# Two graph layers on one core: the 64 edge features are split once, in the first layer's loop, VectorE takes whole blocks in the second layer, and windows cover 32 nodes

## The chip, the cores and the metric

One Trainium2 chip, one of its cores. Five engines work side by side, each through its own list of instructions: TensorE (PE in the profile; PEld is its loading of weights), VectorE (DVE), ScalarE (ACT), GpSimd (POOL) and SyncE (SP), which here only issues DMAs. They wait for each other through semaphores. The metric is the device time of one execution in microseconds (us), the median of the runs.

## The reference

There are 625 nodes with 256 features and 20,625 edges sorted by their target node (two directions of 10,000 random pairs, and a loop on each node). Each edge has 256 features for the first layer and 64 for the second.

```python
# layer 0
e   = relu(edge_attr_256 @ We1 + be1) @ We2 + be2          # 256 -> 512 -> 256, per edge
msg = relu(x[src] + e)
out = mlp2((1 + eps) * x + segment_sum(msg, dst), Wn1, bn1, Wn2, bn2)   # per node
x1  = layernorm(x + out)
# layer 1
ei   = concat([x1[src], edge_attr_64])                     # 320 wide, per edge
core = relu(ei @ W1 + b1) @ W2 + b2
gate = sigmoid(ei @ Wg + bg)
agg  = segment_sum(gate * core, dst)
out  = layernorm(agg + x1) * gamma + beta
return layernorm(x1 + out)
```

## The kernel before

**Numbers.** A product in fp32 is made of products of "fp32r" words: each operand v is split in a rounded part hi = round(v), which ScalarE writes with a Copy, and a rest lo = v - hi, which a subtraction makes; then hi·hi + hi·lo + lo·hi are summed in PSUM. Messages are cut into three bf16 parts before the sum over edges: the upper half of the word itself, the upper half of the rest `rf`, and `low`, what is left.

**Blocks.** Edges go through both layers in 41 blocks of 512 (four tiles of 128 edges; the last block has two tiles). Every buffer of a block exists twice, q = b % 2. All five engines run the same chain of steps, written by hand: in step b TensorE starts block b and finishes blocks b-1 and b-2. Most steps run in a loop of two steps (`run_steps`); what is between two engines is a semaphore.

**Layer 0, step b.** SyncE loads the 256 features of a block (`load0`), ScalarE makes `xh` (`hi`, L384), GpSimd `xl` (`lo`, L313), TensorE does 24 products of 512 columns (`h_mm`, L539), ScalarE and VectorE evacuate and split them (L406, L409, L845), TensorE does 48 products of 256 columns for block b-1 (`z_mm`, L555), VectorE adds the gathered rows of x (L854), ScalarE applies relu (L415), VectorE makes the rest and `low` (L862, L870). GpSimd also issues the four gathers of a block (`gather`, L304).

**The sum over edges** (`scatter`, L523) takes for each of the four tiles and each half of the 256 features the three bf16 parts as weights (128x128) and a one-hot matrix as the moving operand, which has a column for each node of a window: 24 products of 64 columns. The window begins at the first target node of the block. VectorE makes the one-hot matrix (L810) and adds the window to `acc` (L831). A flag made at the start says whether the edges of every block fall in their window; if not, a general path with `NWIN` windows per block runs in both layers. With the given inputs the short path runs.

**Layer 1, step b.** SyncE loads the 64 edge features of a block twice, to rows 0-63 and 64-127 (`load1`, L242 and L243). ScalarE makes `xh` of the 128 rows (L384), GpSimd `xl` (L313). The weights `wp` hold the hi part on rows 0-63 and the lo part on rows 64-127. TensorE: `th_mm` (L673 transposes the gathered rows into PSUM, L679 adds xh·wp and xl·wp on top, 512 columns each, for two halves k), `u_mm` (L694, the gate, eight products of 256 columns), `c_tile` for the four tiles of block b-1 (L708, 7 products each), `scatter` of block b-2 (L523). ScalarE: `rh` twice (L479), `hi`, `gates` (L471). VectorE: `rl` twice (L985), two `gate_sum` (L976), two `m1` (gate times core, L996; the first needs tiles 0 and 1 of `c_tile`, the second tiles 2 and 3), the one-hot, `rest` twice, `add_window`, and `part2`, which makes `low` of tiles 0 and 1, and in the next step of tile 2. `low` of tile 3 is made by GpSimd (`part2_last`, L346). GpSimd also gathers the rows of block b+1 from a table of node products (L304): four indirect DMAs of 128 rows of 2 KB, which may start when the `gate_sum` of two blocks earlier has read the buffer.

## Time and profile before

| | |
|---|---|
| three runs | 882.26, 883.0, 882.84 us; median 882.84 us |
| profiled execution | 883.08 us, its span 881.3 us |
| PE / PEld busy | 835.2 us (95%) / 760.3 us (86%) |
| VectorE busy | 637.5 us (72%) |
| GpSimd busy | 523.2 us (59%) |
| ScalarE busy | 421.9 us (48%) |
| DMA, mean | 118 GB/s; in layer 1 182 GB/s |

The span has three stretches: layer 0 (to about 515 us), the node stage, and layer 1's edges (from about 557 to 858 us), followed by the end of the sums and the layer norms. A row of a timeline gives the start and the length of an instruction; matmuls are pipelined, so a product of 256 columns shows 0.28 us though the next one starts 0.12 us later. How dense an engine is is read from start to start, and from the idle time that a row gives in brackets.

### The profile page before, as it was taken

The page shows a single profiled execution, that of the slowest core. Times are in us where ns is not written, and L with a number is a line of the kernel's source. Part 1 is how long each engine was busy: PE and PEld are TensorE (multiplying, and loading weights), DVE is VectorE, ACT ScalarE, POOL GpSimd, SP SyncE. Part 2 cuts the span into 40 slices and gives each one's busy share as a digit, 9 for nine tenths or more (in the row PEclk, how much of TensorE's full clock was granted, in tenths as well). Part 3 has the DMA queues.
Part 4 walks back from the last instruction along what each step waited for, and adds up shares of the span by engine and source line. Part 5 has one row for each costly group of instructions (what it writes and reads, how often), then busy time and mean ns, then how long its engine had stood idle before and what let it go on. Part 6 is the DMA issues. An engine that isn't in the chain of part 4 may idle for free.

```text
span 881.3 us, 19951 instructions
## 1 busy us (share of the span) xinstructions
PE 835.2 (95%) x7118; PEld 760.3 (86%) x7118; DVE 637.5 (72%) x1082; ACT 421.9 (48%) x651; POOL 523.2 (59%) x459
## 2 busy tenths in 40 slices
PE   6999999999999999999999989799999999999981
PEld 5799988899988999888999976699999999899981
DVE  4486667666677666767667655189989989899884
ACT  4465566655656556565566432143333334343321
POOL 3675556555565555565555301588888888788830
PEclk9899999999999999999999999799999999999996
DMA  4842333222332223322232201566666666666610
GB/s 153 269 139 73 96 95 95 83 64 91 95 95 83 71 83 95 95 90 83 65 95 60 61 4 46 142 197 190 186 181 180 182 187 192 179 193 183 178 35 31
DMA packets 45707, 103.94 MB, mean 118 GB/s; under 512 B 7981, under 2 KB 13593, under 8 KB 45674
## 3 DMA queue, kind: packets, MB, share of 16 engines
q0 software_dynamic: 20864, 63.89, 24.9%
q1 hardware_dynamic: 24378, 39.62, 14.8%
q8 instruction: 18, 0.29, 0.1%
q14 instruction: 15, 0.12, 0.0%
q10 hardware_dynamic: 432, 0.00, 0.0%
HBM read 100.93 MB, written 2.56 MB: 117 GB/s over the span
## 4 chain that ended last, share of the span: by engine, by line
PE 63%; POOL 19%; issue 11%; DMA 3%; DVE 2%; SPq 0%; ACT 0%; ACTq 0%; POOLq 0%; DVEq 0%
PE bank L539 26%; PE bank L555 26%; POOL xg L304 15%; PE bank L523 4%; POOL low L346 2%; POOL xl L313 2%; PE bank L708 1%; DMA be2b<-in_be 1%; DMA xg<-ptab,src_all 1%; PE bank L574 1%; PE bank L640 1%; PE bank L611 1%; DMA ptab<-mf_gate 1%; PE bank L673 1%; PE bank L679 1%
## 5 line engine op out<-in xcount | busy, mean ns | idle before, releaser
L313 POOL TENSOR_TENSOR xl<-raw,xh 128x1024 fp32r<-128x1024 f32 (+2 forms) x81 | 147.5, 1821 | 174.4 <-ACT xh L384 174.4
L304 POOL DMA_INDIRECT xg<-xtab,src_all x162 | 178.4, 1101 | 63.7 <-issue 39.9
L304 POOL DMA_INDIRECT xg<-ptab,src_all x162 | 165.1, 1019 | 54.5 <-issue 44.1
L555 PE MATMUL bank<-we_h,hh 128*128 128x256 f32 x648 | 181.2, 280 | 0.0
L555 PE MATMUL bank<-we_l,hh 128*128 128x256 f32 x648 | 181.0, 279 | 0.0
L555 PE MATMUL bank<-we_h,hl 128*128 128x256 f32 x648 | 180.9, 279 | 0.0
L845 DVE TENSOR_TENSOR hl<-hf,hh 128x512 fp32r<-128x512 f32 (+1 forms) x164 | 114.1, 698 | 76.1 <-ACT hf L409 75.4
L870 DVE TENSOR_TENSOR low<-rf 128x512 bf16<-128x512 f32 (+1 forms) x162 | 150.8, 932 | 0.1
L539 PE MATMUL bank<-xh,we_h 128*128 128x512 f32 (+1 forms) x328 | 134.4, 410 | 8.5 <-issue 6.4
L479 ACT ACTIVATE hh<-bank 128x512 fp32r<-128x512 f32 (+1 forms) x82 | 48.6, 593 | 194.4 <-PE bank L679 194.4
L406 ACT ACTIVATE hh<-bank,be1c 128x512 fp32r<-128x512 f32 (+1 forms) x164 | 112.1, 684 | 50.4 <-PE bank L539 36.3
L862 DVE TENSOR_TENSOR rf<-mf_gate 128x512 f32<-128x512 f32 x162 | 111.0, 686 | 28.6 <-ACT mf_gate L415 28.6
L539 PE MATMUL bank<-xl,we_h 128*128 128x512 f32 (+1 forms) x328 | 130.3, 397 | 0.0
L539 PE MATMUL bank<-xh,we_l 128*128 128x512 f32 (+1 forms) x328 | 130.1, 397 | 0.0
L555 PEld LDWEIGHTS bank<-we_h,hh 128*128 128x128 f32 x648 | 121.6, 188 | 1.8
L555 PEld LDWEIGHTS bank<-we_l,hh 128*128 128x128 f32 x648 | 121.5, 188 | 1.8
L555 PEld LDWEIGHTS bank<-we_h,hl 128*128 128x128 f32 x648 | 121.5, 188 | 0.0
L415 ACT ACTIVATE mf_gate<-mf_gate 128x512 f32<-128x512 f32 x81 | 51.2, 633 | 146.4 <-DVE mf_gate L854 146.4
L409 ACT ACTIVATE hf<-bank,be1c 128x512 f32<-128x512 f32 (+1 forms) x164 | 111.0, 677 | 4.8 <-DVE hl L845 4.8
L854 DVE TENSOR_TENSOR mf_gate<-bank,xg 128x512 f32<-128x512 f32 x81 | 56.0, 691 | 49.4 <-PE bank L555 47.6
L708 PE MATMUL bank<-w_l,hh 128*128 128x256 f32 x324 | 90.8, 280 | 0.0
L708 PE MATMUL bank<-w_h,hh 128*128 128x256 f32 x324 | 90.7, 280 | 0.0
(120 smaller groups left out, 1769.8 us busy)
## 6 DMA issues: line engine op xcount, KB each, us to landing
raw<-in_efT SPq DMA_DIRECT2D x40, 512.0 KB, 3.9
raw<-in_eaT SPq DMA_DIRECT2D x80, 128.0 KB
xg<-xtab,src_all POOLq DMA_INDIRECT x162, 3.2
xg<-ptab,src_all POOLq DMA_INDIRECT x162
ptab<-mf_gate SPq DMA_DIRECT2D x5, 250.0 KB
wn<-in_Wn SPq DMA_DIRECT2D x2, 512.0 KB
xn<-in_x SPq DMA_DIRECT2D x1, 625.0 KB
xtab<-yn SPq DMA_DIRECT2D x1, 625.0 KB
```

The costliest lines, as they stand in the source:

```text
L304: nc.gpsimd.indirect_dma_start(xg[:, q, t, 0:width], None, table, bass.IndirectOffsetOnAxis(ap=src_all[:, b * TPB + t:b * TPB + t + 1].bit ...
L313: nc.gpsimd.tensor_tensor(xl[:, q, 0:n, 0:e], raw[:, q, 0:n, 0:e], xh[:, q, 0:n, 0:e].bitcast(F32), ALU.subtract).then_inc(L[k]["lo_done"], 1)
L406: nc.scalar.activation(hh[:, q, m, 0:e], bank[m][:, 0:e], ACT.Relu, bias=be1c[:, m:m + 1])
L409: nc.scalar.activation(hf[:, m % 2, 0:e], bank[m][:, 0:e], ACT.Relu, bias=be1c[:, m:m + 1]).then_inc(L[0]["h_evac"], 1)
L415: nc.scalar.activation(mf[:, q, tiles, :], mf[:, q, tiles, :], ACT.Relu).then_inc(L[0]["relu_done"], 1)
L539: mm = nc.tensor.matmul(bank[m][:, 0:e], we1[w][:, k, m * P:(m + 1) * P], v[:, q, k, 0:e], start=(n == 0), stop=(n == len(passes) - 1))
L555: mm = nc.tensor.matmul(bank[4 + c][:, (t % 2) * D:(t % 2 + 1) * D], v[:, q, k, t * P:(t + 1) * P], we2[w][:, k, :], start=(n == 0), stop= ...
L708: mm = nc.tensor.matmul(bank[4 + c][:, (t % 2) * D:(t % 2 + 1) * D], lhs, rhs, start=(n == 0), stop=(n == len(passes) - 1))
L845: nc.vector.tensor_tensor(hl[:, q, m, 0:e], hf[:, m % 2, 0:e], hh[:, q, m, 0:e].bitcast(F32), ALU.subtract).then_inc(L[0]["hl_done"], 1)
L854: nc.vector.tensor_tensor(mf[:, q, 2 * c:2 * c + 2, :], bank[4 + c][:, :].rearrange("p (t d) -> p t d", t=2), xg[:, q, 2 * c:2 * c + 2, 0: ...
L862: nc.vector.tensor_tensor(rf[:, q, tiles, :], m, upper(m), ALU.subtract).then_inc(L[k]["rest_done"], 1)
L870: nc.vector.tensor_tensor(low[:, q, tiles, :], rf[:, q, tiles, :], upper(rf[:, q, tiles, :]), ALU.subtract).then_inc(L[k]["mp2_done"], 1)
```

## The change

Three edits.

1. **Edge features split in layer 0's loop.** While layer 0 runs, SyncE loads half a block of the 64 edge features on each half of the rows (`er`, 128 rows of 256), ScalarE writes the hi part (`attr_hi`), GpSimd the lo part (`attr_lo`), and SyncE stores both in device memory (`eparts`). In layer 1 one load brings hi on rows 0-63 and lo on rows 64-127 straight into `xh`. ScalarE's `hi` and GpSimd's `lo` are gone from layer 1. The products of a block stay as many: `xh` (hi and lo) times `wp_hi` (the hi weights on all rows), and `xh` times `wp`, which now is the lo weights on all rows.
2. **VectorE on whole blocks in layer 1.** `gate_sum`, `rest` and `low` are one instruction of 128x1024 each; the two PSUM banks of the gate become one tensor. `low` of the last tile goes from GpSimd to VectorE. `low1(b-2)` now stands behind the first `m1` of step b, and TensorE's `scatter(b-2)` waits for it alone.
3. **`WIN` is 32**: one-hot, window sum and the moving operand of `scatter` are half as wide.

```diff
-WIN = 64
+WIN = 32
@@ SyncE
+            def load_attr(b, half, q):
+                if at_least(b, 2):
+                    sp.wait_ge(e_lo, b - 1)
+                w = tiles_of(b) * P // 2
+                for h in range(2):
+                    sp.dma_start(er[h * DE:(h + 1) * DE, q, 0:w], eaT[:, bass.ds(b * BLK + h * w, w)]).then_inc(e_loaded[q], 16)
+            def store_attr(b, half, q):
+                sp.wait_ge(e_lo, b + 1)
+                w = tiles_of(b) * P // 2
+                for h in range(2):
+                    sp.dma_start(eparts[:, :, bass.ds(b * BLK + h * w, w)].rearrange("n f e -> f n e"),
+                                 ex[h * DE:(h + 1) * DE, q, :, 0:w].bitcast(F32)).then_inc(e_stored[q], 16)
+            def step0(b, half, q):
+                if inside(b):
+                    load0(b, half, q)
+                if inside(b - 2):
+                    load_attr(b - 2, half - 1, q)
+                if inside(b - 4):
+                    store_attr(b - 4, half - 2, q)
...
             load0(2, 1, 0)
             load0(3, 1, 1)
+            load_attr(0, 0, 0)
+            load_attr(1, 0, 1)
@@ GpSimd
             def step0(b, half, q):
                 gather(0, b, xtab, D)
+                attr_lo(b, q)
                 if not isinstance(b, int) or b + 2 < NBLK:
-                    lo(0, b + 2, q, KD)
+                    lo(b + 2, q)
...
-            for b in range(NBLK + 2):
-                step1(b, b // 2, b % 2)
+            for b in range(1, NBLK):
+                gather(1, b, ptab, 2 * D)
@@ ScalarE
                 if inside(b - 1):
                     relu(b - 1, 1 - q, 0)
+                if inside(b):
+                    attr_hi(b, half, q)
                 if not isinstance(b, int) or b + 2 < NBLK:
-                    hi(0, b + 2, half + 1, q, KD)
+                    hi(b + 2, half + 1, q)
...
-                if not isinstance(b, int) or b + 1 < NBLK:
-                    hi(1, b + 1, half + (q == 1), 1 - q, 1)
@@ TensorE
-                pe.wait_ge(S["mp2_done"], 2 * b + pairs_of(b))
-                if k == 1:
-                    pe.wait_ge(S["mp2_pool"], b + 1)
+                pe.wait_ge(S["mp2_done"], 2 * b + pairs_of(b) if k == 0 else b + 1)
@@ VectorE, layer 1, step b
                     if inside(b):
                         rl(b, q, 0)
-                    if inside(b - 2) and pairs_of(b - 2) == 2:
-                        part2(1, b - 2, q, 1)
-                    if inside(b):
                         rl(b, q, 1)
-                        gate_sum(b, half, q, 0)
-                        if pairs_of(b) == 2:
-                            gate_sum(b, half, q, 1)
+                        gate_sum(b, half, q)
                     if inside(b - 1):
                         m1(b - 1, 1 - q, 0)
-                        if pairs_of(b - 1) == 2:
-                            m1(b - 1, 1 - q, 1)
-                        if not gen:
-                            one_hot(1, b - 1, 1 - q, gen)
-                        rest(1, b - 1, 1 - q, 0)
+                    if inside(b - 2):
+                        low1(b - 2, q)
+                    if inside(b - 1) and not gen:
+                        one_hot(1, b - 1, 1 - q, gen)
                     if inside(b - 3) and not gen:
                         add_window(1, b - 3, 1 - q, gen)
                     if inside(b - 1):
                         if pairs_of(b - 1) == 2:
-                            rest(1, b - 1, 1 - q, 1)
-                        part2(1, b - 1, 1 - q, 0)
+                            m1(b - 1, 1 - q, 1)
+                        rest1(b - 1, 1 - q)
```

VectorE in layer 1, the program of one step before (`hl` is `rl`, `mf_gate<-bank,xg` is `gate_sum`, `mf_gate<-bank,mf_gate` is `m1`, `rf` the rest):

```order
L985 SCALAR_TENSOR_TENSOR hl<-bank,hh 128x512 [waits z_mm_l1,rh_done_l1]
L870 TENSOR_TENSOR low<-rf 128x256 [waits rest_done_l1]
L985 SCALAR_TENSOR_TENSOR hl<-bank,hh 128x512 [waits z_mm_l1,rh_done_l1]
L976 TENSOR_TENSOR mf_gate<-bank,xg 128x512 [waits gathered_l1_0,u_mm_l1]
L976 TENSOR_TENSOR mf_gate<-bank,xg 128x512 [waits u_mm_l1]
L996 TENSOR_TENSOR mf_gate<-bank,mf_gate 128x512 [waits summed_l1,gate_done_l1,z_mm_l1]
L996 TENSOR_TENSOR mf_gate<-bank,mf_gate 128x512 [waits gate_done_l1,z_mm_l1]
L810 TENSOR_TENSOR onehot<-iota,dst_r 128x256 [waits summed_l1]
L862 TENSOR_TENSOR rf<-mf_gate 128x512 [waits m_done_l1]
```

And now, the same step:

```order
L1018 SCALAR_TENSOR_TENSOR hl<-bank,hh 128x512 [waits z_mm_l1,rh_done_l1] x2
L997 TENSOR_TENSOR mf_gate<-u_banks,xg 128x1024 [waits gathered_l1_0,u_mm_l1]
L1029 TENSOR_TENSOR mf_gate<-bank,mf_gate 128x512 [waits summed_l1,gate_done_l1,z_mm_l1]
L1010 TENSOR_TENSOR low<-rf 128x1024 [waits rest_done_l1]
L834 TENSOR_TENSOR onehot<-iota,dst_r 128x128 [waits summed_l1]
L845 TENSOR_LOAD first_i
L845 ISA x2
L855 ISA [waits acc_done_l1,summed_l1]
L855 TENSOR_TENSOR acc<-acc,bank 128x2x32
L1029 TENSOR_TENSOR mf_gate<-bank,mf_gate 128x512 [waits gate_done_l1,z_mm_l1]
L1004 TENSOR_TENSOR rf<-mf_gate 128x1024 [waits m_done_l1]
```

The `low` of the block two steps back was finished ahead of `gate_sum`; it now stands behind the first `m1`.

GpSimd in layer 1 before, two blocks:

```order
L304 DMA xg<-ptab,src_all 128x512 [waits h_mm_l1,gate_in_l1]
L304 DMA xg<-ptab,src_all 128x512 x3
L346 TENSOR_TENSOR low<-rf 128x256 [waits summed_l1,rest_done_l1]
L313 TENSOR_TENSOR xl<-raw,xh 128x512 [waits hi_done_l1]
L304 DMA xg<-ptab,src_all 128x512 [waits h_mm_l1,gate_in_l1]
L304 DMA xg<-ptab,src_all 128x512 x3
```

And now, three blocks:

```order
L340 DMA xg<-ptab,src_all 128x512 [waits h_mm_l1,gate_in_l1]
L340 DMA xg<-ptab,src_all 128x512 x3
L340 DMA xg<-ptab,src_all 128x512 [waits h_mm_l1,gate_in_l1]
L340 DMA xg<-ptab,src_all 128x512 x3
L340 DMA xg<-ptab,src_all 128x512 [waits h_mm_l1,gate_in_l1]
```

Only the gathers are left there; in layer 0 GpSimd's step has one instruction more, between the gathers and the `lo` of block b+2:

```order
L340 DMA xg<-xtab,src_all 128x256 [waits m_done_l0]
L340 DMA xg<-xtab,src_all 128x256 x3
L356 TENSOR_TENSOR ex<-er,ex 128x256 [waits e_hi]
L349 TENSOR_TENSOR xl<-raw,xh 128x1024 [waits hi_done_l0]
L340 DMA xg<-xtab,src_all 128x256 [waits m_done_l0]
```

## Rows read from the trace of the kernel before

**Rows 1.** The windows view: layer 0's steady stretch, then layer 1's; busy time per engine.
```profile
49.00:499.00 450.00, 449.50 (x3569) 405.47 (x3565) 312.55 (x448) 269.73 (x409) 251.30 (x186) 1.00 0.28 85
577.00:845.57 268.57, 263.36 (x2736) 250.15 (x2737) 242.94 (x454) 100.99 (x152) 223.89 (x225) 1.00 0.63 182
```

**Rows 2.** Timeline of GpSimd, one step of layer 1: start, length, what.
```profile
703.26 0.96 POOL L304 DMA_INDIRECT xg<-ptab,src_all  x1 [0.16 <-issue]
...
708.22 0.63 POOL L346 TENSOR_TENSOR low<-rf 128x256 bf16<-128x256 f32 x1
708.79 1.30 POOL L313 TENSOR_TENSOR xl<-raw,xh 128x512 fp32r<-128x512 f32 x1
710.25 0.96 POOL L304 DMA_INDIRECT xg<-ptab,src_all  x1 [0.16 <-issue]
```

**Rows 3.** Timeline of TensorE, the same step of layer 1.
```profile
704.14 0.65 PE L673 MATMUL bank<-ident,xg 128*128 128x128 f32 x4 [0.36 <-DMA xg<-ptab,src_all]
...
708.52 0.28 PE L708 MATMUL bank<-w_h,hl 128*128 128x256 f32 x1
708.64 0.28 PE L708 MATMUL bank<-b2r,ones_r 128*128 128x256 f32 x1
...
710.29 0.20 PE L523 MATMUL bank<-onehot,mf_gate 128*128 128x64 bf16 x1
...
711.10 0.65 PE L673 MATMUL bank<-ident,xg 128*128 128x128 f32 x4
```

**Rows 4.** Timelines of VectorE and ScalarE, the same step of layer 1.
```profile
704.04 0.68 DVE L862 TENSOR_TENSOR rf<-mf_gate 128x512 f32<-128x512 f32 x1
704.64 0.28 DVE L831 TENSOR_TENSOR acc<-acc,bank 128x128 f32 x1
...
706.24 0.60 ACT L479 ACTIVATE hh<-bank 128x512 fp32r<-128x512 f32 x1 [0.34 <-PE bank L679]
706.64 0.42 DVE L870 TENSOR_TENSOR low<-rf 128x256 bf16<-128x256 f32 x1
706.97 0.68 DVE L985 SCALAR_TENSOR_TENSOR hl<-bank,hh 128x512 fp32r<-128x512 f32 x1
...
708.84 0.69 DVE L996 TENSOR_TENSOR mf_gate<-bank,mf_gate 128x512 f32<-128x512 f32 x1
710.49 0.69 DVE L996 TENSOR_TENSOR mf_gate<-bank,mf_gate 128x512 f32<-128x512 f32 x1 [0.95 <-PE bank L708]
```

**Rows 5.** Groups by line and shape: busy us, mean ns of one.
```profile
L788 DVE TENSOR_TENSOR we_l<-we_raw,we_h 128x1024 fp32r<-128x1024 f32 x1 | 1.2, 1203 | 0.0
L313 POOL TENSOR_TENSOR xl<-raw,xh 128x256 fp32r<-128x256 f32 x1 | 0.7, 745 | 0.3 <-ACT xh L384 0.3
```

**Rows 6.** End of layer 1, TensorE and VectorE: a sum that waits for `low`.
```profile
851.00 0.36 PE L708 MATMUL bank<-b2r,ones_r 128*128 128x256 f32 x1
...
852.83 1.44 DVE L870 TENSOR_TENSOR low<-rf 128x512 bf16<-128x512 f32 x2
854.32 0.20 PE L523 MATMUL bank<-onehot,mf_gate 128*128 128x64 bf16 x1 [1.42 <-DVE low L870]
```

**Rows 7.** Timeline of TensorE in layer 0: one scatter, and where the next block starts.
```profile
303.46 0.20 PE L523 MATMUL bank<-onehot,mf_gate 128*128 128x64 bf16 x1
...
304.14 0.19 PE L523 MATMUL bank<-onehot,low 128*128 128x64 bf16 x1
304.17 0.48 PE L539 MATMUL bank<-xh,we_h 128*128 128x512 f32 x1
```

**Rows 8.** Start of layer 0: ScalarE, GpSimd, TensorE, SyncE.
```profile
28.79 1.06 ACT L384 ACTIVATE xh<-raw 128x1024 fp32r<-128x1024 f32 x1 [6.81 <-DMA raw<-in_efT]
33.08 2.38 POOL L313 TENSOR_TENSOR xl<-raw,xh 128x1024 fp32r<-128x1024 f32 x1
35.57 0.69 PE L539 MATMUL bank<-xh,we_h 128*128 128x512 f32 x1 [1.85 <-issue]
22.40 1.50 SPq L257 DMA_DIRECT2D w_raw<-in_W  x1
```

More of the change, by code:

```diff
@@ L202, in gnn_two_layers @@
                "oh_done", "acc_done", "u_mm", "rh_done", "rl_done",
-               "gate_in", "gate_done", "mp2_pool", "summed", "all_summed")} for k in range(2)]
+               "gate_in", "gate_done", "summed", "all_summed")} for k in range(2)]
+        e_loaded, e_stored, e_hi, e_lo = two("e_loaded"), two("e_stored"), sem("e_hi"), sem("e_lo")
         loaded = [two("loaded_l0_"), two("loaded_l1_")]
@@ L273, in _ @@
             sp.dma_start(beta_b[:, :], beta.partition_broadcast(P)).then_inc(s_nodew, 16)
-            run_steps(sp, load0, NBLK - 1, first=4)
+            run_steps(sp, step0, NBLK + 3, first=4)
+            sp.wait_ge(e_stored[0], 32 * ((NBLK + 1) // 2))
+            sp.wait_ge(e_stored[1], 32 * (NBLK // 2))
             load1(0, 0, 0)
@@ L714, in step @@
                     if not at_least(b, 1):
-                        u_mm(b, q)
+                        u_mm(b, half, q)
                         th_mm(b, half, q)
@@ L718, in step @@
                         th_mm(b, half, q)
-                        u_mm(b, q)
+                        u_mm(b, half, q)
                     if inside(b - 1):
@@ L876, in step @@
                     if second:
-                        rest(0, b - 2, q, 1)
+                        rest0(b - 2, q, 1)
                     if inside(b):
```

145 lines of the change are left out of this document (74 added, 71 removed).

## The prediction

> **What bounds the kernel now.** I read the windows view first, for the two edge stretches, then the timelines of a single step, then the groups by shape for prices. In layer 0 TensorE is busy 449.50 of 450.00 us, every other engine 70% or less [rows 1]: TensorE alone sets the pace, and only what shortens TensorE's own list can shorten this layer.
>
> In layer 1 three engines are near the limit: of 268.57 us PE is busy 263.36, VectorE 242.94, GpSimd 223.89, and the issue gaps between GpSimd's gathers come on top [rows 1]. The stretch holds 38 steps (it begins at a transpose of block 2 and ends at that of block 40), so a step is 268.57 / 38 = 7.07 us. GpSimd's step has no hole: four gathers from 703.26 on, `low` at 708.22, `xl`, and the next gather at 710.25, 6.99 us later [rows 2]. TensorE's list takes a little less, and waits for a gather's DMA in some steps: at 704.14 it had stood still 0.36 us [rows 3]. Its own next step, without a hole, is 711.10 - 704.14 = 6.96 us, and with the shorter way from the sum to the next block (below) 6.86 [rows 3, 7]. So GpSimd paces layer 1, TensorE is 0.1 to 0.2 us behind, and VectorE stands still 0.95 us in this step, waiting for the second half of the core product [rows 4].
>
> **GpSimd in layer 1: freed.** It loses `low` (0.63) and `xl` (1.30) per block and keeps 5 us of gathers [rows 2]. A gather may start when `gate_sum` of two blocks before is over. With that at 4.6 us after a step's start (worked out below), 5.0 us of issues and the 2.9 us from the last issue's end (708.2, where `low` starts) to the transposes at 711.10 that use it [rows 2, 3], the rows are there at 12.5 us, against two steps of 7.1 or more, 14.2. The DMA wait disappears. What comes next late is TensorE's own list, or what it waits for.
>
> **VectorE in layer 1: a shorter list in a new order.** Start to start a 128x512 instruction costs 0.60 us (704.04 to 704.64, the window's row behind it) and a 128x256 one 0.33 (706.64 to 706.97) [rows 4], so 1024 elements cost about 1.13 before the next starts; its result is there after the 1.20 us that 128x1024 took [rows 5]. The step is rl 2 x 0.60, gate 1.13, m1 2 x 0.60, low 1.13, rest 1.13, and one-hot and window at half size about 0.2 and 0.15: 6.1 us. VectorE does not set the pace.
>
> But the order matters. In step b TensorE runs th, u, four tiles of c(b-1), then the sum of block b-2. Take a step's start, 704.14, as zero. The last product of tiles 0 and 1 starts at 708.52 and lasts 0.28; the first m1 starts at 708.84, that is 4.70 [rows 3, 4]. Nothing moves this: `gate_sum` is done by then, since ScalarE's second rh ends at 706.84, which lets rl start at about 2.75, and one rl and the gate end at 2.75 + 0.60 + 1.20 = 4.55. Behind m1 stands `low1(b-2)`: it starts at 4.70 + 0.60 = 5.30 and ends at 6.50. TensorE takes 0.05 to start after it (852.83 + 1.44 = 854.27, then 854.32) [rows 6], so the sum of b-2 starts at 6.55. TensorE's list is there at 710.29 - 704.14 = 6.15 [rows 3]. Before, `low` of tile 2 was ready at 2.9 and GpSimd's at 4.7, and a sum never waited inside the loop. **A new wait of 0.40 us a step** takes the place of the DMA wait. From the sum's start to the next block was 0.81 in this step and 0.71 in others [rows 3, 7]; they alternate, so 0.76. The step becomes 6.55 + 0.76 = 7.31 less what the sum gains (s). Against 7.07 that is +0.24 x 38 = **+9.2 us** for s = 0. VectorE behind it: one-hot, window, second m1 at 6.8 (it could start at 6.35), rest until 8.5; the next rl may start at 7.31 + 1.8. It holds nobody.
>
> **The sum at 32 columns (s).** The 24 products start 0.68 / 23 = 29.6 ns apart [rows 7]. No row has bf16 products of 32 columns, so s is bounded. If columns set the spacing it halves: s = 24 x 14.8 ns = 0.355 us. If the weights or the issue set it, s = 0. Four transposes of 128 columns take 0.65 us, the last some 0.28 like every row here, so they start 0.12 us apart, and the 256-column products too (708.52 to 708.64) [rows 3]: half the columns, no faster. That row is the nearest, though its words are fp32, so I stay near the unchanged end and take s = 0.06 (27 ns apart). The sum runs 41 times in layer 0, where each 0.01 us is on the path, and 39 times in layer 1: 80 x 0.06 = **-4.8 us**, with ends 0 and -28.4.
>
> The Trainium skill speaks against a halving: "TensorE: Matmul & The Clock Gate", section "Wait — 56ns, not 53.3ns?", says that the start-to-start of matmuls never drops below about 25 ns however few columns they have. The 29.6 ns of the rows at 64 columns does not contradict it. By that rule this term would be -8.8 us.
>
> **Layer 0: work added beside TensorE.** Per block ScalarE gets a Copy of 128x256 (about 0.4), GpSimd a subtraction of 128x256, 0.745 [rows 5], SyncE four DMA issues. ScalarE is busy 269.73 and GpSimd 251.30 of 450 us, 60% and 56%; 37 blocks add 15 and 28 us to them [rows 1]. `xl` of block b+2 is made ten microseconds before TensorE wants it. Cost 0 in the steady part. If that cover failed, 0.4 to 0.75 us a block, 16 to 30 us. The traffic adds 128 KB in and 256 KB out a block to 85 GB/s (DMA share 0.28), which leaves room.
>
> **Layer 0's start: +0.75.** TensorE's block 2 waits for `xl`, 33.08 + 2.38 = 35.46, start 35.57 [rows 8]. `attr_lo(0)` now stands ahead of it on GpSimd: 0.745 more. On ScalarE `attr_hi(0)` stands ahead of `hi(2)` and waits for a load that is queued behind two loads of 512 KB; `hi(2)` already waited 6.81 us for its own, until 28.79. The new load, issued where the 22.40 row is now, may land some 3 us later, and `hi(2)` would end at 32.7, before GpSimd's gathers end at 33.08. Bounds: 0 (if the PE wait there is something else) to 3.
>
> **End of layer 1: +0.75.** The sum of block 39 waits for low1(39), which now stands behind the m1 of block 40: m1 0.60 and low 1.20 after the last product of c(40) (851.00, 14 products of 0.12, then 0.2: 852.9) give 854.7 [rows 6], plus the late sum before it, so 855.1 against 854.32 [rows 6].
>
> The node stage loses a small cast (0.4) off the path: 0. One load of 128 rows in place of two of 64 rows moves the same bytes, off the path: 0.
>
> **Sum.** 9.2 - 4.8 + 0.75 + 0.75 = +5.9. On the profiled execution's 883.08 us that makes 889.0; the median of the runs is 0.24 lower, so **888.7 us**. With s = 0 it is 893.5.
>
> **The rivals.**
> 1. *A floor a little under the row.* The products get closer than 27 ns and then stick: at a sixth under the 29.6 ns of [rows 7], s = 0.12 - 0.01 = 0.11, the term is -8.8 and the time 884.7 us, on the edge of what a measurement can tell. Against it: each product also loads 128x128 weights, which may go no faster than the 29.6 ns seen. This is where the page's 25 ns would put it.
> 2. *Columns set the spacing* (the other side). 24 sums at half spacing take 0.355 off each step, on the path in layer 0: 10.7 - 28.4 = -17.7, 865 us. For it: 64 columns at 2.4 GHz, which is the granted clock here (1.00), are 26.7 ns, near 29.6. It decides above s = 0.155, that is under 23 ns. Against: the transposes.
> 3. *No new wait.* If `low1` does not come late (m1 starts earlier than I read, or the block of 1024 is done sooner), TensorE runs without a hole: 6.86 + 0.05 - 0.06 = 6.85 a step, -0.22 x 38 = -8.4, -2.5 in layer 0, +1: 873 us. For it: both waits of GpSimd are really gone, and 0.40 is a small margin. Against: both terms of the chain, 0.60 and 1.20, are measured.
> 4. *Layer 0 pays.* If `attr_lo` holds GpSimd long enough that VectorE's `low`, slow beside GpSimd in this layer, delays TensorE, 0.35 a block: +14, 903 us. Against: VectorE has 137 us free in 450.
> 5. *A block spans more than 32 nodes* and the general path runs with 20 windows a block: 512 edges at 33 a node are 16 nodes, and 32 would need half the density. Over 20 x 0.6 us a block and layer, far beyond 1500 us.
>
> **How the numbers follow.** Forecast 0.50, rival 1 0.25, rival 2 0.08, rival 3 0.09, rival 4 0.07, rival 5 0.01. A change within 0.2% (881.1 to 884.6 us) can't be told from none. Rivals 2 and 3 are faster: with a small share of 1, 0.17. Rival 1 sits at the edge and gives most of "same", 0.19. The rest, 0.64, is slower. The range 881 to 895 takes in the forecast from s = 0 to 0.11 with about 1.5 us either way, and leaves out rivals 2 to 5; the mass inside is about 0.78.
>
> **What will show it.** In the profile after: a wait of the sum L545's products for VectorE's low L1010, about 0.4 us, in each step of layer 1, and m1 starting 4.7 us into the step; no wait for the gathers; steps of 7.2 to 7.3 us; first products of successive steps of layer 0 shorter apart by s; the 24 products 25 to 30 ns apart. I am wrong if there are steps under 7.0 us, if the sums stand 15 ns apart, or if TensorE waits in layer 0's steady part.

## The result, and the profile after

The changed kernel took 893.07 us (median of 5 runs, 889.48 to 895.37) against 883.0 us for the kernel before (5 runs, 882.26 to 884.77): a ratio of 1.0108, with a 95% interval of 1.0089 to 1.0127. It is slower by about 1.1%; 888.7 us had been forecast. The profiled execution took 894.34 us, its span is 892.1 us, so it lies 1.3 us above the median.

First the windows view of after, over the same 37 steps of each layer (columns as in [rows 1]: window, length, busy time of PE, PEld, VectorE, ScalarE, GpSimd with counts, granted clock, DMA share, GB/s):

```profile
48.90:495.90 447.00, 445.03 (x3560) 401.28 (x3556) 314.18 (x447) 281.23 (x446) 287.49 (x224) 1.00 0.40 119
583.85:855.60 271.75, 257.50 (x2671) 239.55 (x2667) 240.18 (x334) 79.35 (x111) 181.72 (x145) 1.00 0.62 175
```

Layer 0 is still TensorE's: 445.03 of 447.00 us busy. In layer 1 every engine has room now: TensorE is busy for 257.50 of 271.75 us, VectorE for 240.18, GpSimd for 181.72. Before, TensorE's share there was 98% [rows 1]; now it is 95%. A stretch in which the busiest engine became less busy and the time longer has a new wait. The waits view of TensorE and GpSimd over the same window names it (engine, line, releaser; us in total, times, longest):

```profile
POOL xg L340 <- DVE mf_gate L997: 47.1, 35, 2.2
...
PE bank L547 <- DVE low L1010: 12.8, 37, 0.4
...
PE bank L697 <- DMA xg<-ptab,src_all: 0.9, 2, 0.8
```

In every one of 37 steps the sum (L547) waits for VectorE's `low` (L1010); TensorE stands idle 0.35 us there on the average. The wait for the gathered rows, which before stood here with this row,

```profile
PE bank L673 <- DMA xg<-ptab,src_all: 6.0, 12, 1.2
```

is all but gone. GpSimd, which had no hole before [rows 2], now stands still 47.1 us for `gate_sum`.

Where the 10.8 us of span went, by the start of the same product in both traces:

| stretch | before | after | difference | forecast |
|---|---|---|---|---|
| start to first product of block 3, layer 0 | 49.16 | 48.91 | -0.25 | +0.75 |
| 37 steps of layer 0 | 449.28 | 446.98 | -2.30 | -2.2 |
| block 40 of layer 0 to first transpose of layer 1 | 64.54 | 65.36 | +0.82 | about 0 |
| transposes of blocks 0 to 2 | 14.02 | 13.94 | -0.08 | about 0 |
| block 2 to 3, layer 1 | 6.83 | 8.66 | +1.83 | +0.2 |
| 37 steps of layer 1 | 261.74 | 271.75 | +10.01 | +6.6 |
| block 40's transpose to last sum | 12.22 | 12.97 | +0.75 | +0.75 |
| rest of the span | 23.51 | 23.53 | +0.02 | 0 |

A step of layer 1 takes 271.75 / 37 = 7.345 us after 261.74 / 37 = 7.074 before. One such step, VectorE first (start, length, what, idle before it):

```profile
594.35 1.21 DVE L997 TENSOR_TENSOR mf_gate<-u_banks,xg 128x1024 f32<-128x1024 f32 x1
595.71 0.69 DVE L1029 TENSOR_TENSOR mf_gate<-bank,mf_gate 128x512 f32<-128x512 f32 x1
596.32 1.21 DVE L1010 TENSOR_TENSOR low<-rf 128x1024 bf16<-128x1024 f32 x1
...
597.78 0.68 DVE L1029 TENSOR_TENSOR mf_gate<-bank,mf_gate 128x512 f32<-128x512 f32 x1
598.50 1.23 DVE L1004 TENSOR_TENSOR rf<-mf_gate 128x1024 f32<-128x1024 f32 x1
```

and TensorE: its first transpose, the last product ahead of the sum, the first and last product of the sum, the next step's transpose.

```profile
591.03 0.64 PE L697 MATMUL bank<-ident,xg 128*128 128x128 f32 x4
...
597.04 0.28 PE L732 MATMUL bank<-w_h,hl 128*128 128x256 f32 x1
597.59 0.19 PE L547 MATMUL bank<-onehot,mf_gate 128*128 128x32 bf16 x1 [0.27 <-DVE low L1010]
...
598.18 0.18 PE L547 MATMUL bank<-onehot,low 128*128 128x32 bf16 x1
598.29 0.65 PE L697 MATMUL bank<-ident,xg 128*128 128x128 f32 x4
```

The first `m1` starts at 595.71, which is 4.68 us into the step. `low` starts 0.61 later, ends at 597.53, and the sum starts 0.06 after that, 6.56 into the step. TensorE's own list ended some 0.3 us earlier. Before, the sum started 6.15 into the step of [rows 3], and 6.09 to 6.15 in all others.

### The profile page after: what moved, and what is told of

It is laid out like the page before. It is cut to its first block, busy times and chain, and to the rows that moved or that the text cites. A ratio compares the mean times of both kernels' runs of the same rounds, so it can differ in the third digit from the quotient of the medians.

```text
span 892.1 us, 20154 instructions
## 1 busy us (share of the span) xinstructions
PE 832.3 (93%) x7118; PEld 752.9 (84%) x7118; DVE 641.5 (72%) x961; ACT 413.6 (46%) x651; POOL 518.2 (58%) x418
## 4 chain that ended last, share of the span: by engine, by line
PE 79%; DVE 7%; DMA 5%; issue 4%; POOL 2%; DVEq 2%; ACT 1%; SPq 0%; ACTq 0%; POOLq 0%
PE bank L579 25%; PE bank L563 13%; PE u_banks L563 12%; PE bank L732 7%; PE bank L547 6%; PE bank L697 5%; DVE low L1010 4%; PE bank L701 2%; PE bank L703 2%; DMA xg<-ptab,src_all 2%; PE u_banks L718 2%; PE u_banks L719 2%; POOL xg L340 2%; DVEq L845 2%; PE bank L598 1%
## 5 line engine op out<-in xcount | busy, mean ns | idle before, releaser
L340 POOL DMA_INDIRECT xg<-ptab,src_all x162 | 199.5, 1231 | 104.6 <-DVE mf_gate L997 50.8
L892 DVE TENSOR_TENSOR low<-rf 128x512 bf16<-128x512 f32 x81 | 112.8, 1393 | 0.1
L356 POOL TENSOR_TENSOR ex<-er,ex 128x256 fp32r<-128x256 f32 (+1 forms) x41 | 38.0, 926 | 123.7 <-ACT ex L413 123.6
L349 POOL TENSOR_TENSOR xl<-raw,xh 128x1024 fp32r<-128x1024 f32 (+1 forms) x40 | 95.0, 2374 | 6.9 <-ACT xh L405 6.6
L732 PE MATMUL bank<-w_h,hl 128*128 128x256 f32 x324 | 90.3, 279 | 0.0
L1018 DVE SCALAR_TENSOR_TENSOR hl<-bank,hh 128x512 fp32r<-128x512 f32 (+1 forms) x82 | 56.1, 685 | 46.1 <-ACT hh L507 45.2
L886 DVE TENSOR_TENSOR rf<-mf_gate 128x512 f32<-128x512 f32 x81 | 59.4, 733 | 29.6 <-ACT mf_gate L443 29.6
L563 PE MATMUL bank<-xh,we_h 128*128 128x512 f32 (+1 forms) x164 | 69.3, 423 | 11.0 <-issue 4.1
L434 ACT ACTIVATE hh<-bank,be1c 128x512 fp32r<-128x512 f32 (+1 forms) x82 | 56.1, 684 | 37.5 <-PE bank L563 33.3
```

The source lines that it names most:

```text
L340: nc.gpsimd.indirect_dma_start(xg[:, q, t, 0:width], None, table, bass.IndirectOffsetOnAxis(ap=src_all[:, b * TPB + t:b * TPB + t + 1].bit ...
L349: nc.gpsimd.tensor_tensor(xl[:, q, :, 0:e], raw[:, q, :, 0:e], xh[:, q, :, 0:e].bitcast(F32), ALU.subtract).then_inc(L[0]["lo_done"], 1)
L434: nc.scalar.activation(hh[:, q, m, 0:e], bank[m][:, 0:e], ACT.Relu, bias=be1c[:, m:m + 1])
L563: mm = nc.tensor.matmul(bank[m][:, 0:e], we1[w][:, k, m * P:(m + 1) * P], v[:, q, k, 0:e], start=(n == 0), stop=(n == len(passes) - 1))
L732: mm = nc.tensor.matmul(bank[4 + c][:, (t % 2) * D:(t % 2 + 1) * D], lhs, rhs, start=(n == 0), stop=(n == len(passes) - 1))
L886: nc.vector.tensor_tensor(rf[:, q, tiles, :], m, upper(m), ALU.subtract).then_inc(L[0]["rest_done"], 1)
```

## The experiments

The runs of each group shared a chip with the kernel before, whose medians there were 882.1 to 882.5 us. The short diffs are against the changed kernel unless the text says otherwise. One question per group: what costs the time, what paces layer 1 if that is taken away, and what the 32 columns are worth.

### Which edit loses

**Edit 2 alone** (VectorE on whole blocks and `low1` behind the first `m1`; features as before, sums at 64 columns):

```diff
-WIN = 32
+WIN = 64
-            def load_attr(b, half, q):
-            def store_attr(b, half, q):
...
+                sp.dma_start(raw[0:DE, q, 0, 0:tiles_of(b) * P], eaT[:, bass.ds(b * BLK, tiles_of(b) * P)]).then_inc(loaded[1][q], 16)
```

> The kernel before with the second edit alone: gate_sum, rest and low of 128x1024, low1 behind the first m1, all of low on VectorE; GpSimd keeps xl of layer 1; 64 nodes a window. Theory 1: the wait of the sum for low1 is there as in the changed kernel, the sum is 0.71 long: a step of 7.35 to 7.4 us, 38 x 0.3 = +11 us, 894 us. Rival (the loss of the changed kernel comes from the gathers meeting the load from device memory): 883 us or less, since GpSimd has lost low.

Measured: 893.74 us (4 runs), ratio 1.0128, 1.01 to 1.0156; a step of layer 1 takes 7.372 us. Its waits in the loop of layer 1:

```profile
POOL xl L316 <- ACT xh L374: 29.6, 35, 3.0
...
PE bank L511 <- DVE low L975: 12.8, 37, 0.4
```

It has the wait of the changed kernel to the tenth, 12.8 us in 37 sums, and its whole loss. GpSimd, which here still makes `xl`, has slack of its own: it does not pace the step.

**Edit 1 alone** (features split in layer 0; VectorE's halves, GpSimd's `low` of the last tile and 64 columns as before):

```diff
-WIN = 32
+WIN = 64
...
+            for b in range(NBLK + 2):
+                if b + 1 < NBLK:
+                    gather(1, b + 1, ptab, 2 * D)
+                if inside(b - 2):
+                    part2_last(b - 2, b % 2)
```

> The kernel before with the first edit alone: edge features split in layer 0's loop and loaded from device memory; VectorE's order, GpSimd's low and 64 nodes a window as before. Theory 1: GpSimd loses 1.3 us a step (xl) and TensorE's own list, 6.9 us, sets layer 1: 37 x -0.17 = -6.5 us, -0.3 at layer 0's start, +1.8 for the late third block: about 877 us. Rival (the extra traffic and the work in layer 0 cost what is won): 883 us or more.

Measured: 884.18 us (10 runs), ratio 1.0011, 0.9993 to 1.0029: no difference, where I had expected 877. The step is 7.089 us although GpSimd lost its 1.30 us of `xl` [rows 2]. The waits say what takes the place of the work removed:

```profile
POOL xg L340 <- DVE mf_gate L1015: 47.3, 35, 1.6
...
PE bank L713 <- DMA xg<-ptab,src_all: 4.8, 11, 1.2
```

GpSimd now stands idle 47.3 us until `gate_sum` gives the buffer free, and TensorE waits for the rows as it did before. One such wait, GpSimd's gathers and `low`, then TensorE:

```profile
696.53 0.96 POOL L340 DMA_INDIRECT xg<-ptab,src_all  x1 [1.60 <-DVE mf_gate L1015]
697.79 0.95 POOL L340 DMA_INDIRECT xg<-ptab,src_all  x1 [0.30 <-issue]
699.05 1.07 POOL L340 DMA_INDIRECT xg<-ptab,src_all  x1 [0.30 <-issue]
700.42 1.10 POOL L340 DMA_INDIRECT xg<-ptab,src_all  x1 [0.30 <-PE bank L719]
...
705.52 0.65 PE L713 MATMUL bank<-ident,xg 128*128 128x128 f32 x4 [0.27 <-DMA xg<-ptab,src_all]
```

The last issue ends at 701.52 and the transpose starts 4.0 us later. My sum had taken 2.9 us for that from [rows 2, 3], at a place where nothing waited. But where TensorE did wait in the kernel before, it was the same. Before the transposes of [rows 3] at 704.14, which had waited 0.36 us, the last issue was this one, and it ends 2.9 us ahead of them:

```profile
700.28 0.95 POOL L304 DMA_INDIRECT xg<-ptab,src_all  x1 [0.30 <-issue]
```

In the 12 steps of before that wait for rows it is 2.75 to 3.08 us, and 2.8 to 3.2 in the kernel with 32 columns alone. In the 11 waits of edit 1 alone, in its 37 steps of layer 1, it is 3.1 to 4.0. So the arrival became later with edit 1, and that took back what GpSimd had gained.

**Edit 3 alone** (the kernel before with `WIN = 32`):

```diff
-WIN = 64
+WIN = 32
```

> The kernel before with one edit alone, the sums at 32 columns. My theory: layer 0, which TensorE sets, gains about 0.06 us a step, some 2.3 us; layer 1, which there waits for its gathered rows, gains nothing, as the wait grows by what the sum loses; 880 to 881 us against 882.5. The rival that the columns alone set the spacing of products (14 instead of 29 ns): 865 to 870. The rival that the ranges' bookkeeping costs as much as it gives: 882.5.

Measured: 877.75 us (6 runs), ratio 0.9952, 0.9936 to 0.9967: 4.5 us faster than the kernel before, 2 to 3 us more than I expected. Layer 0's 37 steps lose 2.3 us. Layer 1's 37 steps lose only 0.9 us (260.84 against 261.74) and still wait for rows:

```profile
PE bank L673 <- DMA xg<-ptab,src_all: 5.9, 14, 1.3
```

The rest lies outside the loops: block 3 of layer 0 starts 0.85 us earlier, and what follows the last transposes of layer 1 is 1.1 us shorter. The profiled executions of all kernels here differ there by more than that (block 3 starts between 47.4 and 49.9 us), so it is not assigned.

The three edits alone make +0.1%, +1.3% and -0.5%, together +0.9%, against the +1.1% of all three (the intervals reach 0.15 to 0.3% each way). The loss is edit 2's, and the columns give a part of it back.

### Is it the place of `low1` or its length?

**`low1` in two halves, in the same place:**

```diff
-                r = rf[:, q, 0:tiles_of(b), :]
-                nc.vector.tensor_tensor(low[:, q, 0:tiles_of(b), :], r, upper(r), ALU.subtract).then_inc(L[1]["mp2_done"], 1)
+                for c in range(pairs_of(b)):
+                    r = rf[:, q, 2 * c:2 * c + 2, :]
+                    ins = nc.vector.tensor_tensor(low[:, q, 2 * c:2 * c + 2, :], r, upper(r), ALU.subtract)
+                ins.then_inc(L[1]["mp2_done"], 1)
```

> The changed kernel with low1 in the same place, but as two instructions of 128x512. Theory 1 (its place behind the first m1 makes the sum late, not its being one block): m1 0.60 + 0.60 + 0.68, so low is done 0.08 us later than now, the wait of the sum stays, the step is 7.35 to 7.45 us and the time 893 to 897 us. Rival (one long instruction, which holds the shared port, is what costs): the step falls under 7.2 us.

Measured: 895.96 us (one run), step 7.452. The sum waits until both halves are done, so the work behind the first `m1` is as long as before; what this run tests is whether one long instruction is worse than two short ones. It is not. The wait grows, and no other takes its place:

```profile
PE bank L547 <- DVE low L1011: 17.4, 36, 0.9
```

**`low1` at the end of a step, right behind `rest1` of the same block:**

```diff
-                    if inside(b - 2):
-                        low1(b - 2, q)
...
+                        low1(b - 1, 1 - q)
```

> The changed kernel with one line moved: VectorE makes low1(b-1) right behind rest1(b-1), at the end of step b, in place of low1(b-2) behind the first m1. Theory 1 (the place of low1 is the new wait): the sum finds low1 done, TensorE's list runs without a hole, a step of layer 1 takes 6.9 us in place of 7.34, 37 x 0.45 = -16 to -17 us, so 875 to 878 us; rl starts some 0.5 us later in a step and nobody waits for it. Theory 2 (the whole-block instructions hold GpSimd's gathers back, and the time follows the gathers): the wait for low goes, a wait for the gathers takes its place, and the step stays over 7.1 us, 885 us or more.

Measured: 880.88 us (10 runs), ratio 0.9965, 0.9947 to 0.9982; step 7.109. Moving this one instruction takes 12 us off the changed kernel. The sum no longer waits inside the loop, but the step is not the 6.9 us that I expected, because the old wait is back (the wait for `low` in the second row is one, behind the loop):

```profile
PE bank L697 <- DMA xg<-ptab,src_all: 7.1, 14, 1.9
PE bank L547 <- DVE low L1010: 1.0, 1, 1.0
```

The 7.1 us are 0.19 a step, the whole distance from 7.109 to 6.9. By the medians this kernel is 3 us slower than edit 3 alone (877.75), though the intervals overlap: with `low1` out of the way, edits 1 and 2 still gain nothing.

**`low1` between the two `rl` and `gate_sum`:**

```diff
+                    if inside(b - 2):
+                        low1(b - 2, q)
...
-                    if inside(b - 2):
-                        low1(b - 2, q)
```

> The changed kernel with low1(b-2) between the two rl and gate_sum. Theory 1: low is done at 4.6 us of a step, the sum does not wait, but gate_sum ends 1.1 us later and the first m1 too (5.7 instead of 4.7); the gathers, which wait for gate_sum, start 1.1 us later: 5.7 + 5.9 of issues + 2.9 of landing = 14.5 us over two steps, so the step is 7.2 to 7.3 us through the wait for the gathers, 888 to 892 us. Theory 2 (only low's lateness counts, gathers have room): 6.9 us a step, 876 us.

Measured: 885.38 us (10 runs), ratio 1.0031, 1.0014 to 1.0048, less than the 888 to 892 that I had expected; step 7.181. Here `gate_sum` comes 1.15 us later (it ends 5.67 us into a step on the average, not 4.52), the gathers that wait for it as well, and TensorE waits for their rows:

```profile
PE bank L697 <- DMA xg<-ptab,src_all: 10.4, 25, 1.7
```

So the two places trade one wait for the other: ahead of `gate_sum` it delays the rows, behind the first `m1` it delays the sum, and the second costs more (7.345 against 7.181). It also shows how near the rows are: a delay of 1.15 us of `gate_sum` shows in 25 of 37 steps.

### What holds the step at 7.1 us once `low1` is out of the way?

Two runs on the version with `low1` at the end, each with less for the DMA engines to move.

**Gathers of rows half as long** (those of layer 0's table, so layer 1 computes other messages):

```diff
-                gather(1, b, ptab, 2 * D)
+                gather(1, b, xtab, D)
...
-                                        xg[:, q, 0:nt, D:2 * D], ALU.add).then_inc(L[1]["gate_in"], 1)
+                                        xg[:, q, 0:nt, 0:D], ALU.add).then_inc(L[1]["gate_in"], 1)
```

> e1_low_last with gathers of half the bytes in layer 1 (rows of 1 KB from the table of layer 0, used for both halves: the messages of layer 1 are other ones). Same number of gathers and issues. Theory A and B alike: the waits for gathers vanish and the step is 6.8 to 6.9 us. A third theory (GpSimd's issues, not the bytes, make the arrival late): the arrival stays as late and the step at 7.1 us.

**Half of the load from device memory** (the other half of a block's edge features stays that of an earlier one):

```diff
-                e = tiles_of(b) * P
+                e = tiles_of(b) * P // 2
```

> e1_low_last with only the first half of the columns of each block loaded from device memory in layer 1 (the other half keeps old values, so layer 1's gates and messages are other ones). Theory C (the load of 256 KB, issued 3 us into a step, meets the last gathers and delays their arrival): 128 KB less a step at some 200 GB/s is 0.6 us, the arrival comes earlier by up to that and the step falls to 6.9 to 7.0 us. Without that contention the step stays at 7.1 us.

Measured, one run each: 866.37 us with a step of 6.853, and 872.1 us with a step of 6.885. From 580 to 840 us TensorE waits for rows once in each:

```profile
PE bank L697 <- DMA xg<-xtab,src_all: 0.6, 1, 0.6
```
```profile
PE bank L697 <- DMA xg<-ptab,src_all: 1.7, 1, 1.7
```

GpSimd issues as many gathers, four in 5.13 and 5.17 us against 5.34. What set 7.1 is a chain over two steps: in the version with `low1` at the end, `gate_sum` ends 4.9 us into a step, the first gather follows 0.3 later, four issues take 5.3, and the rows are there 3.75 after the last one (the middle of the 14 waits): 14.2 us, two steps of 7.1. Every link counts. These two runs shorten the last one and leave the issues nearly as they are, and that is enough; so the load of a block's edge features is a part of it. Its bytes are the same in before, but not its place: now it writes `xh` itself and so waits for the u products of two blocks earlier. SyncE's first issue of a block in before (128 KB; a second one of 128 KB follows), beside the first gather of its step (604.07), and the one issue of 256 KB in the version with `low1` at the end, with its last gathers and the transposes that wait for the rows:

```profile
604.08 0.47 SPq L242 DMA_DIRECT2D raw<-in_eaT  x1
```
```profile
603.74 1.41 POOL L340 DMA_INDIRECT xg<-ptab,src_all  x1 [0.31 <-issue]
605.46 0.95 POOL L340 DMA_INDIRECT xg<-ptab,src_all  x1 [0.30 <-issue]
...
606.12 0.33 SPq L275 DMA_DIRECT2D xh<-eparts  x1
...
610.01 0.65 PE L697 MATMUL bank<-ident,xg 128*128 128x128 f32 x4 [0.16 <-DMA xg<-ptab,src_all]
```

There the load falls beside the last gather, whose rows are awaited 3.6 us after its issue ends. No run moved the load alone, so its place, its being one transfer and its coming from `eparts` are not told apart.

### The gate first

If the rows come late because `gate_sum` comes late, then `gate_sum` can be made earlier. TensorE runs the gate's products u ahead of the transposes and th, and VectorE runs `gate_sum` ahead of the two `rl`, on top of `low1` at the end:

```diff
+                        gate_sum(b, half, q)
...
-                        gate_sum(b, half, q)
-                    if inside(b - 2):
-                        low1(b - 2, q)
...
+                        low1(b - 1, 1 - q)
@@ TensorE
+                pe.wait_ge(loaded[1][q], 16 * (half + 1))
...
-                        th_mm(b, half, q)
                         u_mm(b, half, q)
+                        th_mm(b, half, q)
```

The first added line of TensorE stands in `u_mm`, which now reads `xh` first.

> The changed kernel with low1 at the end of a step (as in e1_low_last), u_mm ahead of th_mm on TensorE and gate_sum ahead of the two rl on VectorE. In e1_low_last the gathers still paced layer 1 (a step of 7.11 us): gate_sum ended 4.9 us into a step, and from there to the arrival of the block two steps later it took 8 to 9.3 us. Theory A (this loop over two steps sets e1's pace): gate_sum ends some 1.5 us earlier and the gathered rows are wanted 0.95 us later, so the waits for gathers vanish, a step is TensorE's list, 6.8 to 6.9 us, and the time is 870 to 874 us. Theory B (the DMA engines are full and deliver a block in 7.1 us whatever starts it): the step stays at 7.1 us, 880 us.

Measured: **866.88 us (5 runs, 863.43 to 867.76), ratio 0.9819, 0.9795 to 0.9843.** It is 15 us under before (882.11 us on the same chip), 26 us under the changed one, and 14 under the version with `low1` at the end, from which it differs by the order alone. The windows view from block 2's transposes to block 40's, 38 steps:

```profile
573.83:832.20 258.37, 258.33 (x2732) 246.53 (x2733) 243.66 (x342) 81.52 (x114) 150.19 (x148) 1.00 0.66 189
```

TensorE is busy 258.33 of 258.37 us, 6.80 us a step. VectorE's `gate_sum`, now first in its step, the first and last of the gathers that wait for it, and the transposes that use them, two steps on:

```profile
704.80 1.22 DVE L997 TENSOR_TENSOR mf_gate<-u_banks,xg 128x1024 f32<-128x1024 f32 x1
...
706.29 0.94 POOL L340 DMA_INDIRECT xg<-ptab,src_all  x1 [1.83 <-DVE mf_gate L997]
...
710.04 1.32 POOL L340 DMA_INDIRECT xg<-ptab,src_all  x1 [0.30 <-issue]
...
716.91 0.60 PE L697 MATMUL bank<-ident,xg 128*128 128x128 f32 x4
```

The last issue ends at 711.36, 5.5 us before the transposes; with arrivals of up to 4.2 us in the kernels that waited there is room. `gate_sum` is done 3.8 us into its step, which here starts with the u products (702.23), where the changed kernel has it done at 4.5; and the transposes, which want the rows, come 0.9 us later in the step.

**The same with edit 1 alone under it** (VectorE's halves and GpSimd's `low` kept, sums at 64 columns): are the whole blocks needed?

```diff
+                        gate_sum(b, half, q, 0)
+                        if pairs_of(b) == 2:
+                            gate_sum(b, half, q, 1)
                         rl(b, q, 0)
...
@@ TensorE
-                        th_mm(b, half, q)
                         u_mm(b, half, q)
+                        th_mm(b, half, q)
```

> The split of the edge features alone (sums at 64 columns, VectorE's operations on half blocks and GpSimd's part of low as before), with the gate's products first and the gate's sum first on VectorE. If the late gathers were what held the split alone at 7.09 a step, the step falls to TensorE's list, about 6.85 to 6.9, and the kernel to 872 to 876 us; if the whole blocks of VectorE were needed for it, a wait for gate_sum's or low's halves stays and it is 880 or more.

Measured: 873.49 us (4 runs), ratio 0.9883, 0.9858 to 0.9908; 38 steps in 261.64 us, 6.885 each, all of it TensorE's:

```profile
575.63:837.27 261.64, 261.64 (x2733) 250.32 (x2734) 241.07 (x455) 81.57 (x114) 182.64 (x186) 1.00 0.66 187
```

They are not: against the version with whole blocks at the same 64 columns (below, 871.9 us) the intervals overlap almost wholly. The new order was not tried on the kernel before itself, without edit 1.

### What the 32 columns are worth

**The changed kernel at 64 columns, and the gate-first kernel at 64 columns:**

```diff
-WIN = 32
+WIN = 64
```

> The changed kernel with the projected sums at 64 columns instead of 32. My theory (24 products of a sum at about 29.5 ns instead of about 25.6): 0.1 us more in each step that ends without the loop's branch, nothing in the others, so about 0.06 a step: layer 0 some 2 us longer, layer 1 some 2 to 4 us longer, since each sum there starts when low has ended and its length comes on top; 897 to 899 us. The rival that the gap of the loop's branch hides nothing: 0.1 in all 80 steps, 901. The rival that the columns are worth nothing: 893.

> The kernel with low behind rest at the end of the step and the gate's products and sum moved ahead, here with 64 columns. No wait for gathers or for low is left in its steady loop, so TensorE sets both layers: about 0.05 to 0.06 us for each of 80 sums on top of 866.9, 871 us. If columns are worth nothing 867; if 0.1 in each sum, 875.

Measured: 893.56 us (4 runs), ratio 1.0127, 1.0108 to 1.0146, and 871.9 us (4 runs), ratio 0.9878, 0.9859 to 0.9897. In the changed kernel the columns make 0.2% and the intervals overlap: not told apart by the times, where I had expected 897 us or more at 64 columns. The traces tell it apart: layer 0's 37 steps take 449.19 us in place of 446.98, layer 1's 272.99 in place of 271.75. The latter is 0.034 a step, but the trace at 32 columns has 0.9 us of waits for rows in it and that at 64 none; without them it is 0.058 a step, as in layer 0. Where TensorE alone sets both layers, in the gate-first pair, they are worth 871.9 - 866.9 = 5.0 us, 0.063 for each of 80 sums.

The products are closer at 32 columns: from 597.59 to 598.18, 23 spacings in 0.59 us, 25.7 ns, against 29.6 [rows 7]. That is 0.10 us a sum. From a sum's start to the next block's first product the traces show:

| | without the loop's branch | with it |
|---|---|---|
| 64 columns, layer 0 | 0.71 | 0.89 to 0.94 |
| 32 columns, layer 0 | 0.61 | 0.87 to 0.93 |
| 64 columns, layer 1 (the changed kernel at 64) | 0.70 to 0.71 | 0.81 to 0.85 |
| 32 columns, layer 1 | 0.61 (0.70 in the step above) | 0.79 to 0.86 |

A sum shorter by 0.1 us moves the next block by 0.1 where the code runs straight on, and by 0.01 to 0.02 where the loop turns: there the profile puts the idle time ahead of the next block down to issue (3.5 us of the weight load's in 16 of layer 0's 37 steps), not to the sum. About every other step ends so, which is why the mean is 0.06.

## Why the prediction was right, and where its steps were off

**The new wait of the sum: right in place and kind, 0.1 us too small.** The chain was m1 at 4.70, `low` at 5.30 to 6.50, the sum at 6.55. The rows above say 4.68, 5.29, 6.50 and 6.56. But that is one of two steps. In the other the sum starts 6.70 to 6.74 into the step:

```profile
603.08 0.69 DVE L1029 TENSOR_TENSOR mf_gate<-bank,mf_gate 128x512 f32<-128x512 f32 x1 [0.23 <-PE bank L732]
603.68 1.22 DVE L1010 TENSOR_TENSOR low<-rf 128x1024 bf16<-128x1024 f32 x1
```

With its transpose at 598.29, `m1` starts at 4.79, although the c product that it needs ends at 4.66, as in the other step (4.64): it starts 0.13 us behind that product and not 0.04, and the sum 0.13 behind `low` and not 0.06. The two kinds of step alternate in the loop; why the hops are longer in one is not shown. I had read one step and taken it for all. The mean is 6.62 in place of 6.55; before it was 6.12, so the sum comes 0.50 us later, where I had 0.40. From the sum to the next step it is 0.73 in place of 0.70, and that difference is about the 0.9 us of two waits for rows. Together 7.345 against my 7.25, so 37 x 0.095 = 3.5 us, which is the difference of the table's sixth row and most of the 4.4 us by which the forecast was low. The experiments bear the mechanism out: the same instruction moved behind `rest1` takes the wait away, and cut in two at the same place it does not.

**s, the sum at 32 columns: the value right, its reason not.** I put 0.06 us a sum; the pairs of kernels show 0.063 where TensorE sets the pace. I had chosen 27 ns a product, and it is 25.7 in all sums, which alone would make 0.10; the loop's branch swallows it in half of them. By that measure rival 1 had the right spacing and the wrong consequence. The Trainium skill's "TensorE: Matmul & The Clock Gate", section "Wait — 56ns, not 53.3ns?", has the spacing of small products never below about 25 ns: the 25.7 ns of the trace agrees. The halving of rival 2 (14.8 ns) is refuted by the same rows.

In layer 1 of the changed kernel the term was on the path as booked: 0.058 a step by the two traces, once the waits for rows are taken out.

**GpSimd freed: the DMA wait did disappear, but with nothing to spare.** I put the rows at 4.6 + 5.0 + 2.9 = 12.5 us, against two steps of 14.2. In the changed kernel `gate_sum` ends at 595.56, 4.53 into the step. The gathers and the transposes that use them:

```profile
595.83 0.95 POOL L340 DMA_INDIRECT xg<-ptab,src_all  x1 [1.20 <-DVE mf_gate L997]
597.08 1.27 POOL L340 DMA_INDIRECT xg<-ptab,src_all  x1 [0.30 <-issue]
598.66 1.88 POOL L340 DMA_INDIRECT xg<-ptab,src_all  x1 [0.30 <-issue]
600.85 0.95 POOL L340 DMA_INDIRECT xg<-ptab,src_all  x1 [0.30 <-issue]
...
605.64 0.64 PE L697 MATMUL bank<-ident,xg 128*128 128x128 f32 x4
```

The first starts 0.27 after `gate_sum`'s end, the four take 5.97 us and not 5.0, and so the last issue ends 10.8 us into the step; the transposes come 3.84 us later, at 14.6. Where TensorE did wait in the loops of the three kernels with edit 1 that are told of above (alone, with `low1` at the end, with `low1` ahead of `gate_sum`), the rows took 2.9 to 4.2 us, mostly 3.4 to 4.0. So my 12.5 should have been some 14.2 to 14.8: just hidden under two steps of 7.35, and not hidden under two of 6.9. This step of the prediction failed, and mainly in one term. I had put the load at 0, as the same bytes off the path; with edit 1 the arrival grew from the 2.9 us, which was right for the kernel before, to about 3.7. The gathers' length of 5.0 was right for before as well (5.04 on the average), but became 6.0 in this kernel, where they fall beside VectorE's whole blocks (last section). It cost the forecast nothing, since the new wait hid it, but rival 3 (873 us) rested on it: without the new wait the kernel takes 880.9 us. Only with the gate's sum moved ahead does the step of 6.85 that it named appear (6.80).

**Layer 0's steady part: right.** 449.50 of 450.00 us busy before, 445.03 of 447.00 after; the step fell by 0.062 us. GpSimd's added subtraction and VectorE's longer `low` are hidden, rival 4 is out.

**Layer 0's start: wrong in sum, though the chain is there.** The rows of after that answer to [rows 8] show it, ScalarE, GpSimd and TensorE:

```profile
30.25 0.42 ACT L413 ACTIVATE ex<-er 128x256 fp32r<-128x256 f32 x1 [8.74 <-DMA er<-in_eaT]
30.58 1.04 ACT L405 ACTIVATE xh<-raw 128x1024 fp32r<-128x1024 f32 x1
...
32.28 0.75 POOL L356 TENSOR_TENSOR ex<-er,ex 128x256 fp32r<-128x256 f32 x1
32.96 2.36 POOL L349 TENSOR_TENSOR xl<-raw,xh 128x1024 fp32r<-128x1024 f32 x1
...
35.42 0.51 PE L563 MATMUL bank<-xh,we_h 128*128 128x512 f32 x1 [3.50 <-POOL xl L349]
```

`attr_lo` stands in front of `xl` and costs its 0.68 us; but GpSimd was at that point 0.8 us earlier (32.28 against the 33.08 of [rows 8]), so TensorE starts at 35.42 against 35.57. Over all profiles here, block 3 of layer 0 starts at 49.1 us on the average in the eleven kernels with this edit (47.56 to 49.93) and at 48.3 in the three without it (47.37 to 49.16). That is the sign and about the size of the term, but one execution scatters by more, so it stays open.

**Layer 1's end: right.** `low1(39)` behind the `m1` of block 40, as forecast:

```profile
863.92 1.21 DVE L1010 TENSOR_TENSOR low<-rf 128x1024 bf16<-128x1024 f32 x1
...
865.19 0.19 PE L547 MATMUL bank<-onehot,mf_gate 128*128 128x32 bf16 x1 [1.92 <-DVE low L1010]
```

The wait of [rows 6] grew from 1.42 to 1.92 us; with its effects the last sum comes 0.75 us later than before, counted from block 40's transposes.

**The third block, not foreseen: a lower clock.** In the profiled execution TensorE stood still 2.70 us ahead of block 2 of layer 1, and its first products show longer, 1.12 us where the same row is 0.65 elsewhere. The windows view of the 8.66 us (columns as in [rows 1]) has the reason:

```profile
575.19 1.12 PE L697 MATMUL bank<-ident,xg 128*128 128x128 f32 x4 [2.70 <-DMA xg<-ptab,src_all]
```
```profile
575.19:583.85 8.66, 8.38 (x72) 7.75 (x73) 5.01 (x7) 2.15 (x3) 4.05 (x5) 0.81 0.58 153
```

The granted clock is 0.81 there, against 1.00 in the same 6.83 us of before: a part of it ran at the lower of the two levels. Four of the fourteen profiles have this, at 0.79 to 0.81, and take 8.27 to 8.66 us for the block: the changed kernel, edit 1 alone, `low1` ahead of `gate_sum`, and the half load. In the other ten the clock is 1.00 and it takes 6.72 to 7.30. The changed kernel at 64 columns is one of those (7.26). All four have edit 1, but seven others with edit 1 do not show it, so whether the change brings it on stays open. It makes most of the +1.83 us in the table.

**The range and the chances.** 893.07 us lies inside 881 to 895, near the "s = 0" end of 893.5, for another reason than that. "Slower" had 0.64.

## What to carry to other kernels

Where an instruction is moved in an engine's list, look for who reads its result and when, before counting what the engine saves: VectorE had 10% of its time free, and a single `low` placed behind the first `m1` made the kernel 12 us slower than the same kernel with it at the end of the step. When a wait goes away, ask what is late next by the chain (who frees the buffer, how long until the first issue, how long until the last row lands), and ask of every link whether the change moves it: here the rows' arrival was read rightly, and then became 0.8 us later once another load had moved beside it. Here the lever was the producer at the head of that chain: running the gate's products and its sum first gained 14 us (866.88 against 880.88) without one instruction less.

## What the runs showed of the hardware

- The rows of a block's four gathers (2 KB a row, 128 rows each) were there 2.75 to 3.08 us after the last issue ended where TensorE waited for them in the kernel before, with the load of 256 KB elsewhere, and 2.9 to 4.2 us in the kernels with edit 1, which load beside the last gathers; with half of that load, or with rows half as long, the waits were gone but for one.
- A gather's issue takes 0.95 us and up to 1.90 us beside VectorE's instructions of 128x1024. In the rows above, the one of 598.66 (1.88) starts while `rest` runs (598.50 to 599.73) and that of 600.85 (0.95) runs beside `rl`. Of the 144 issues in the changed kernel's 37 steps, the 38 that meet neither `rest` nor `low` take 0.95 to 0.97 us; the 106 that do take 1.37 on the average. `rest` and `low` read both operands from SBUF, `rl` one of its two from PSUM. How many are hit depends on how the steps fall: the mean is 1.03 us before, 1.26 in the changed kernel and 1.05 in the same kernel at 64 columns. The Trainium skill's "SBUF — State Buffer", section "Who interferes with whom", has VectorE and GpSimd share one pair of ports, as an exclusive lock, and has an instruction with both inputs in SBUF take the shared read side; that fits. The same section reports a probe in which such a `tensor_tensor` did not hold up DMAs issued by GpSimd; the issues here were held up. No run here tried it apart.
- Products of 128x32 bf16 with 128x128 weights start 25.7 ns apart, those of 128x64 29.6 ns, and a loop's branch hides 0.08 to 0.09 us of a shorter tail on TensorE: 0.10 us gained in straight code, 0.01 to 0.02 across the branch.
